# Where TensorE writes the rows of B in a state-space scan: two rows and one convolution moved in its list

**Profile.** The page is one execution under the profiler, slowest core; times in us unless marked ns, Lnnn a source line. Parts: engine busy times, 40 slices in busy tenths (PEclk is TensorE's granted clock), DMA queues, the critical chain, the costliest instruction groups (busy, mean ns, idle before and its releaser), DMA issues. The chain is left out here.

```text
span 11145.2 us, 120102 instructions
## 1 busy us (share of the span) xinstructions
PE 9224.6 (83%) x28388; PEld 3678.0 (33%) x28388; DVE 9307.9 (84%) x8366; ACT 6251.7 (56%) x8875; POOL 7870.5 (71%) x4310
## 2 busy tenths in 40 slices
PE   3888888887888888888788888888867999999997
PEld 1222222222222222222222222222224655655654
DVE  5998888988989898889988989989875777777775
ACT  2666666666666666666666666666643333333332
POOL 2888888888888888888888888888862333333332
PEclk8888888898888888988888888888888999999998
DMA  4333333333333333333333333333321001011010
GB/s 163 75 92 87 82 93 82 92 88 87 92 82 92 88 82 93 82 92 90 89 90 82 92 87 85 91 83 92 87 82 36 25 26 31 25 28 29 25 28 20
DMA packets 495717, 826.77 MB, mean 74 GB/s; under 512 B 72568, under 2 KB 210976, under 8 KB 492704
## 3 DMA queue, kind: packets, MB, share of 16 engines
q1 hardware_dynamic: 494880, 817.61, 28.4%
HBM read 470.26 MB, written 75.50 MB: 49 GB/s over the span
## 5 line engine op out<-in xcount | busy, mean ns | idle before, releaser
L1007 POOL TENSOR_TENSOR hc<-h,cq 128x1024 f32<-128x1024 f32 x2048 | 4797.9, 2359 | 993.8 <-DVE h L863 952.7
L747 ACT ACTIVATE dA<-dt,A 128x512 f32<-128x512 f32 x4096 | 2759.9, 684 | 2134.2 <-DVE h L863 2118.8
L863 DVE TENSOR_TENSOR_SCAN h<-dA,state,dbx 128x512 f32<-128x512 f32 x3200 | 3856.2, 1262 | 91.2 <-ACT dA L747 52.4
L592 PE MATMUL yp<-hc,both 128*64 128x512 f32 x8192 | 2317.5, 666 | 529.2 <-POOL hc L1007 528.5
L842 DVE TENSOR_TENSOR dbx<-u,bB 128x2048 f32<-128x2048 f32 x800 | 1820.6, 2276 | 710.1 <-PE bB L582 641.7
L582 PE MATMUL bB<-dbc,sel 128*128 128x512 f32 x1600 | 1097.2, 774 | 385.6 <-DVE dbx L842 379.0
L592 PEld LDWEIGHTS yp<-hc,both 128*64 128x64 f32 x8192 | 470.7, 143 | 2213.8 <-issue 1226.4
L863 DVE TENSOR_TENSOR_SCAN h<-dA,state,dbp 128x512 f32<-128x512 f32 x896 | 1090.2, 1260 | 9.9 <-ACT dA L747 1.6
L997 POOL TENSOR_TENSOR dbp<-u,bq 128x1024 f32<-128x1024 f32 x448 | 1056.0, 2357 | 24.3 <-DMA bq<-cd 14.8
L1958 POOL TENSOR_TENSOR a_X<-a_X,a_qn 128x512 f32<-128x512 f32 x128 | 208.1, 1656 | 881.4 <-PE a_bc L1332 758.6
L1968 POOL TENSOR_TENSOR a_half<-a_l 128x256 f32<-128x256 f32 x256 | 188.0, 734 | 864.7 <-DVE a_l L1829 864.7
(11 more groups left out here) (246 smaller groups left out, 14059.3 us busy)
## 6 DMA issues: line engine op xcount, KB each, us to landing
cq<-cd SPq DMA_DIRECT2D x1024, 256.0 KB, 3.9
dt<-dt SPq DMA_DIRECT2D x1024, 128.0 KB, 2.3
u<-u SPq DMA_DIRECT2D x1024, 128.0 KB, 2.3
bq<-cd SPq DMA_DIRECT2D x448, 128.0 KB, 3.8
xs<-in_x_dram SPq DMA_DIRECT2D x16, 2048.0 KB, 7.8
xn<-in_x_dram SPq DMA_DIRECT2D x32, 1024.0 KB, 5.5
xr<-in_x_dram SPq DMA_DIRECT2D x32, 1024.0 KB, 6.4
x<-xr SPq DMA_DIRECT2D x32, 1024.0 KB, 5.8
```

What stands on the lines that cost most here:

```text
L592: ins = mm(yp[m * HALF:(m + 1) * HALF, s % 2, :], k["both"][:, :], hc[s % HR][:, m, :], start=False, stop=(s >= NS - 2))
L747: A(dA[dA_bank(s, m)][:, :], dt2[q][:, s % 2, m, :], ACT.Exp, scale=k["A"][:, s % 2 * NM + m, s // 2:s // 2 + 1]).then_inc(dA_ready, 1)
L863: nc.vector.tensor_tensor_scan(h[s % HR][:, m, :], dA[dA_bank(s, m)][:, :], src[:, f, m, :], start, ALU.mult, ALU.add).then_inc(scan_done, 1)
L1007: tt(hc[s % HR][:, :, :], h[s % HR][:, :, :], cq[part % 2][:, kk % CPAIRS, :].unsqueeze(1).broadcast_to([P, NM, T]), ALU.mult).then_inc(hc ...
```

**Timings so far.**

| what | value |
|---|---|
| time, median of 3 | 11135.66 us (11129.66 to 11137.85) |
| the profiled execution | 11146.99 us, span 11145.2 us |
| busy in the whole span | PE 83%, DVE 84%, ACT 56%, POOL 71% |
| busy from 200 to 8200 us (state-space stage), of 8000 us | PE 6531.07, DVE 7166.86, ACT 5139.10, POOL 6929.87 us |
| granted TensorE clock from 200 to 8200 us | 0.88 of full speed |

**Computes.**

```python
dt = softplus(einsum("blr,er->ble", dt, dt_proj_w) + dt_proj_b)
A = -exp(A_log)
def step(h, inp):
    dt_t, B_t, C_t, x_t = inp
    dA = exp(dt_t[:, :, None] * A)
    h = dA * h + (dt_t * x_t)[:, :, None] * B_t[:, None, :]
    y = einsum("bds,bs->bd", h, C_t)
    return (h, y)
y = ys + xc * D_param
y = y * silu(z)
return einsum("bld,od->blo", y, out_proj_w)
```

**Change tried.** In TensorE's list four things move. The row of pair 3 goes ahead of the gate matmuls of the next block; the row of pair 4 goes from step 6 (behind the step-size matmuls) to step 5 (ahead of the sums of steps 2 and 3). At step 0 the row of pair 1 and the convolution into bank bQ go ahead of the sums of steps 12 and 13 of the block before. No instruction is added or removed, and no other engine's list changes.

```diff
-        SPREAD_PE = {6: 4, 8: 5, 10: 6}
+        SPREAD_PE = {8: 5, 10: 6}
...
                     if s == 0:
+                        spread(i, ch, 1)
+                        if after:
+                            conv(i, ch + 1, 1)
                         if before:
                             total(g - 1, 12)
-                        spread(i, ch, 1)
-                        if before:
                             total(g - 1, 13)
-                        if after:
-                            conv(i, ch + 1, 1)
                     elif s == 1:
                         if before:
                             total(g - 1, 14)
...
                     elif s == 3:
                         skip_term(g, ch % 2)
                         total(g, 0)
+                        spread(i, ch, 3)
                         if after:
                             gate(i, ch + 1)
-                        spread(i, ch, 3)
                     elif s == 4:
                         if after:
                             xproj(i, ch + 1)
                         total(g, 1)
                         if before:
                             out(g - 1, i, ch - 1)
+                    elif s == 5:
+                        spread(i, ch, 4)
                     if after and s == DT_PE:
                         step_size(i, ch + 1)
                     if s in SPREAD_PE:
```

**Outcome.** The edit saved 1.6% of the run time.

The changed kernel takes 10952.40 us (median of 4, 10945.74 to 10957.08) against 11136.76 us of the kernel before in the same comparison: ratio 0.9835, 95% interval 0.9818 to 0.9852. All of the gain is made in the state-space stage: VectorE starts the first product of the last block at 8043.42 us instead of 8232.06, 189 us earlier, of 191 us between the two profiled executions.

What follows compares the result with a forecast made beforehand. VectorE, busy 90% of the 8,000 us state-space stage, was taken as the engine to shorten. 128 x (1.52 + 0.1), about 205 us, taken as 190, gave 10,945 us from 11,145, range 10,890 to 11,045; faster 0.84.

Steps and rivals of the forecast that it cites:

- Pair 4: VectorE's 1.52 us wait for bank bB before pair 4's product goes in each of 128 blocks, 195 us.
- step-size matmuls, now 1 us later, would fit: TensorE's step-size matmuls, passed by pair 4's row, come 1 us later; taken to fit, with no cost counted.
- Pair 3: VectorE's 2.92 us wait before pair 3's product: only about 0.1 us gained, the rest turning into a wait for dA.
- about 13 us of gain: Pair 3's term in the sum: about 0.1 us a block gained, over 128 blocks.
- hangs on the scans before, not on bank bB: The chain to step 5's decay on ScalarE, first ready at about 4025.2, was said to depend on earlier scans only.
- Step 0: Start of the block: sums of steps 12 and 13 come up to 5 us later; no gain counted.
- the split of the 638 us: VectorE's 638.3 us wait for bank bB: 374 before pair 3 and 195 before pair 4, 569 in all.
- GpSimd: Waits 1 to 3 us a block for late sums, should not reach VectorE; if beyond its slack, 11,315 us.
- took off 15 for blocks that differ: The summed gain of about 205 us was taken as 190, as not all blocks are alike.

**Why the prediction was right, and where its terms were not.**

The forecast was 10,945 us, 190 us of gain; measured were 10,952 us and a gain of 184. TensorE writes the row of B of each pair of states into the one bank bB, VectorE multiplies it with u, and VectorE's scans need that product and the decay dA, which ScalarE computes. The main cause is the one that was named: the row of B for pair 4 is in its bank before VectorE wants it. With that move alone the kernel took 10,957 us against 11,144, 187 us faster.

| kernel, us | time (before beside it) | VectorE waits for bB | for dA |
|---|---|---|---|
| before | 11136.76 | 638.3 | 54.0 |
| whole change | 10952.40 (11136.76) | 111.9 | 418.0 |
| row of pair 4 alone | 10956.64 (11143.68) | 426.3 | 54.0 |
| row of pair 3 alone | 11256.77 (11143.68) | 372.8 | 405.9 |
| step 0 alone | 11094.10 (11143.68) | 572.6 | 53.9 |
| rows of pair 4 and step 0 | 10895.10 (11143.54) | 403.4 | 53.8 |
| whole change, pair 3's row ahead of the skip term | 10886.63 (11143.54) | 19.8 | 450.1 |

**Pair 4: right.** 1.52 us read in one block, times 128, made 195 us; the move alone gave 187. By all blocks the wait was 173 us. The move also shortened the waits before the other pairs by about 40 us, and 55 us went into a longer wait for the DMA of u; so the agreement of 187 with 195 is closer than the reading of one block deserved. That the step-size matmuls, now 1 us later, would fit was assumed: ScalarE's wait for them rose from 17 to 72 us in the kernel with this move alone (74 in the changed kernel). Whether the longer wait for u comes from there was not tried; in the changed kernel that wait is 37 us, less than the 48 before.

**Pair 3: the mechanism right, the sign wrong.** The prediction said that of 2.92 us only 0.1 would be gained, since the next scan also waits for the decay of step 5, which ScalarE computes behind the gate's activations. That is what happened: VectorE's wait for dA rose from 54 to 418 us, and with the gate's activations cut to 4 elements a partition it fell to 325 and the time by 65 us. But about 13 us of gain were counted, and the move costs 57 us in the changed kernel (10,895 us with it undone) and 113 us when made alone (11,257 us against 11,144). The step that failed is that the chain "hangs on the scans before, not on bank bB". It also hangs on TensorE: the gate matmuls are a part of it, and the row's matmul of about 1 us was put right ahead of them. Where TensorE gets there after ScalarE has freed the banks, that 1 us makes the decay late. With the row ahead of the skip term instead, where TensorE waits for VectorE in nearly every block (127 times, 333 us, in the changed kernel), the kernel took 10,887 us: an early row does no harm, only its place before the gate does. ScalarE's wait for the gate matmuls rises with it: 255.5 us in the changed kernel, 211.7 with the row behind the gate.

The block that the prediction read could not show this. In it TensorE waited 1.70 us for ScalarE before the gate, and the row fits into that:

```profile
4015.40 1.98 PE L587 MATMUL yp<-xc,ddiag 128*128 128x512 f32 x4 [2.09 <-DVE yg L875]
...
4020.10 1.13 PE L495 MATMUL bP<-xn,w_z 128*128 128x512 f32 x2 [1.70 <-ACT xc L700]
```

In other blocks the four skip matmuls (the term D times xc that TensorE puts into the sum; first line) take 2.4 to 3.8 us instead of about 2, and part or all of the 1.70 us is gone. In the changed kernel the granted clock from the skip matmuls to the gate is 1.00 on average in the blocks of about 2 us and 0.67 in the others. Counting both kinds in the traces, and as late each block whose gate starts over 0.2 us after ScalarE has freed bank bP:

| kernel | blocks of about 2 us, of these late | blocks of 2.4 us or more, of these late | lateness in all blocks, us |
|---|---|---|---|
| before | 76, 0 | 51, 15 | 20 |
| whole change | 63, 0 | 64, 64 | 73 |
| whole change, pair 3's row behind the gate | 68, 0 | 59, 10 | 15 |
| row of pair 3 alone | 44, 0 | 83, 83 | 84 |

So the move costs nothing where TensorE kept its full clock: there VectorE's waits at pair 3, for the row and for dA together, are 3.1 us a block with the row moved and with it put back. Where the clock had fallen, the gate is late in every block, and these waits are 4.6 us against 3.9. The lateness that the move adds, 73 less 15 us, is as much as the 57 us that it costs. This is a count in the traces: no run kept the clock up.

**Step 0: missed.** The forecast put no gain there. The change moves three rows, not the two that its title names, and pair 1's is the third. Made alone, the change at step 0 is 50 us faster, because the row of pair 1 had stood behind the sum of step 12, and VectorE waited for it, chiefly in every fourth block (1.60 us in one such block, 67 us over all). The step that failed is the split of the 638 us: the two waits of the block that was read made 569, and the other 69 were left unexplained.

**GpSimd: right.** The forecast had it wait 1 to 3 us a block for the late sums. Its wait for the sums of TensorE rose from 36 to 270 us, 2.0 us a time, and it did not reach VectorE: GpSimd's idle time behind the scans shrank from 945 to 542 us, and the move that makes it wait is the one that gained 50 us.

So the total came out closer than its terms: 187 for pair 4, 50 for step 0 and 57 lost on pair 3 make 180, where the forecast had 195, 0 and 13, about 205 with its rounding, and took off 15 for blocks that differ. Step 0 and pair 3 happened to cancel, which is luck. That pair 3's move alone costs 113 us and not 57 is in part explained: VectorE's waits at pair 3 (for the row and for dA) are 55 us longer there too, and another 39 us are a longer wait before pair 1's product, which the change at step 0 shortens; why that wait grows was not followed.

TensorE's granted clock does not rank these kernels. Over a whole execution it is 0.901 to 0.905 of full speed in the kernel before and 0.912 to 0.916 with pair 4's row moved alone. But with step 0 changed alone the kernel is 50 us faster at 0.900 to 0.902, and with pair 3's row put back it is 57 us faster than the changed kernel at 0.906 to 0.908 against 0.910 to 0.913. How much of the 187 us comes through the clock was not separated.

Ahead of the decay of step 5 ScalarE makes two table loads of 1.28 us, and ScalarE's next activation starts 1.30 us after each load began (3988.18 to 3989.48, 3993.40 to 3994.70). The Trainium skill, "ScalarE: Activation LUTs", section "What ACT_TABLE_LOAD costs", puts a switch of tables at about 2.66 us, half of it a drain. The 1.28 us agree; a drain of that size is not seen here, and the measurement decides.

**What to carry to other kernels.**

A wait shows only the limit that ended last: before an operand is made to come earlier, read when the consumer's next operands come, here the decay two instructions on, whose chain ended within 0.1 us of the wait that was removed. In an engine's list, moving one instruction up moves all that it passes down, so ask which of those heads a chain of another engine; put it into a place where the engine waits anyway, and see that it waits there in every kind of block: the 1.70 us of room in the block read did not suffice for a matmul of 1 us in 64 of 127 blocks of the changed kernel. And when a wait is multiplied from one block, compare the product with the sum over all blocks and look for what is missing in blocks of another kind.

**What the runs showed of the hardware that was not expected.**

TensorE's granted clock falls inside a block, in some blocks and not in others. In one block of the changed kernel TensorE stood idle for 2.01 us behind VectorE, and the four skip matmuls that followed took 3.65 us instead of 1.98; the granted clock (the column behind the five busy times) was 1.00 before, 0.53 in that stretch, so mostly its lower level of 1.2 GHz, and 1.00 again behind it:

```profile
3922.30 3.65 PE L587 MATMUL yp<-xc,ddiag 128*128 128x512 f32 x4 [2.01 <-DVE yg L876]
```

```profile
3919.00:3920.90 1.90, 1.29 (x6) 0.14 (x2) 1.53 (x2) 1.12 (x3) 1.90 (x2) 1.00 0.57 220
...
3922.30:3925.90 3.60, 3.60 (x6) 1.06 (x6) 3.60 (x4) 1.84 (x3) 3.60 (x3) 0.53 0.00 0
3925.90:3928.00 2.10, 2.10 (x8) 0.81 (x8) 1.06 (x1) 1.61 (x3) 2.10 (x2) 1.00 0.00 0
```

A longer wait for the same product of VectorE, 3.09 us in another block of the same kernel, was followed by skip matmuls of 1.98 us at a granted clock of 1.00:

```profile
3985.52 1.98 PE L587 MATMUL yp<-xc,ddiag 128*128 128x512 f32 x4 [3.09 <-DVE yg L876]
```

So the length of the wait alone does not tell whether the clock falls; what does was not found. The slow kind is common: 51 of 127 blocks in the kernel before, 64 in the changed one. All blocks in which the moved row of pair 3 made the gate late are of it.
